# Step sizes as four side-by-side products, then transposed; the first state in two halves of heads

**Profiler page.** The page is one execution under the profiler, slowest core; times in us unless marked ns, Lnnn a source line. Parts: engine busy times, 40 slices in busy tenths (PEclk is TensorE's granted clock), DMA queues, the critical chain, the costliest instruction groups (busy, mean ns, idle before and its releaser), DMA issues.

```text
span 484.3 us, 7367 instructions
## 1 busy us (share of the span) xinstructions
PE 444.2 (92%) x2539; PEld 321.4 (66%) x2539; DVE 311.1 (64%) x840; ACT 217.8 (45%) x432; POOL 200.1 (41%) x238
## 2 busy tenths in 40 slices
PE   7778999899999899999999999979789989999892
PEld 5547588667787676666666679759456746667772
DVE  1888716289989983333333315868796979977685
ACT  2325642696535446333333323111774863563435
POOL 3796597101108692000000003387760337885424
PEclk9999999999999999999999999989999999999997
DMA  7940000400000000222222000000000000000002
GB/s 134 274 101 1 2 1 1 126 2 1 1 1 2 0 0 1 64 64 62 62 64 63 2 0 1 1 0 3 0 1 0 2 0 0 2 0 2 1 0 87
DMA packets 24812, 13.70 MB, mean 28 GB/s; under 512 B 7100, under 2 KB 24392, under 8 KB 24776
## 3 DMA queue, kind: packets, MB, share of 16 engines
q1 hardware_dynamic: 24776, 13.24, 10.6%
HBM read 12.18 MB, written 1.05 MB: 27 GB/s over the span
## 4 chain that ended last, share of the span: by engine, by line
PE 60%; DVE 17%; ACT 6%; POOL 6%; issue 5%; DMA 2%; SPq 1%; ACTq 0%; POOLq 0%; DVEq 0%
PE ps L1963 6%; PE ps L1925 5%; PE ps L1967 5%; DVE arena_b L1484 3%; PE ps L1764 3%; PE ps L1757 3%; PE ps L2015 3%; PE ps L1821 3%; PE ps L1811 3%; DVE arena_a L1345 2%; PE ps L1803 2%; PE ps L1898 2%; PE ps L1641 2%; PE ps L2160 2%; DVE bn L1188 2%
## 5 line engine op out<-in xcount | busy, mean ns | idle before, releaser
L604 POOL TENSOR_SCALAR rstd<-mv 128x4 f32<-128x4 f32 x32 | 7.8, 243 | 199.8 <-issue 106.9
L1392 DVE TENSOR_TENSOR arena_a<-ps,arena_b 128x320 f32<-128x320 f32 (+1 forms) x64 | 31.4, 491 | 67.1 <-PE ps L1967 53.4
L960 ACT ACTIVATE arena_b<-ps 128x320 f32<-128x320 f32 (+1 forms) x64 | 27.9, 436 | 58.9 <-PE ps L1963 58.7
L1963 PE MATMUL ps<-arena_b,arena_a 128*128 128x320 f32 x128 | 46.1, 444 | 2.0 <-DVE arena_a L1392 1.1
L607 POOL TENSOR_TENSOR rstd<-rstd,mhalf 128x4 f32<-128x4 f32 x32 | 34.8, 1088 | 2.5
L1196 DVE TENSOR_SCALAR x_tok<-x_tok,mv,rstd 128x128 f32<-128x128 f32 x72 | 26.0, 423 | 12.9 <-POOL rstd L607 12.2
L1963 PEld LDWEIGHTS ps<-arena_b,arena_a 128*128 128x128 f32 x128 | 22.9, 190 | 16.4 <-issue 7.1
L1967 PE MATMUL ps<-arena_b,arena_a 128*128 128x320 f32 x96 | 33.7, 433 | 0.0
L1291 DVE SCALAR_TENSOR_TENSOR arena_a<-arena_a 128x128 f32<-128x128 f32 x126 | 33.3, 342 | 0.0
L1186 DVE TENSOR_TENSOR x_tok<-ps,x_tok 128x512 f32<-128x512 f32 x20 | 13.7, 684 | 25.5 <-PE ps L1764 15.1
L1188 DVE BATCH_NORM_STATS2 bn<-x_tok 128x6 f32<-128x128 f32 x128 | 27.9, 281 | 1.1
(11 more groups left out here) (289 smaller groups left out, 1081.2 us busy)
## 6 DMA issues: line engine op xcount, KB each, us to landing
arena_a<-in_L_ffn_w SPq DMA_DIRECT2D x16, 192.0 KB, 2.8
arena_a<-in_L_ffn_w SPq DMA_DIRECT2D x8, 224.0 KB, 2.4
x_tok<-in_L_attn_x SPq DMA_DIRECT2D x4, 256.0 KB, 6.9
arena_a<-in_L_ffn_w SPq DMA_DIRECT2D x32, 32.0 KB, 2.5
out<-x_tok SPq DMA_DIRECT2D x4, 256.0 KB, 2.3
arena_a<-in_L_ffn_w SPq DMA_DIRECT2D x2, 256.0 KB, 6.2
arena_a<-in_L_attn_W_q SPq DMA_DIRECT2D x1, 512.0 KB, 5.1
arena_a<-in_L_attn_W_k SPq DMA_DIRECT2D x1, 512.0 KB, 6.4
```

Of the source, the lines that this page charges most:

```text
L960: a.activation(esil[dst, n % 2, :], ps[src, 4 + n % 2, 0:HALF_SLOTS], ACT.Silu).then_inc(s_sil, 1)
L1392: v.tensor_tensor(eh[r, e % 2, j, HALF_SLOTS * hb:HALF_SLOTS * (hb + 1)], ps[r, (6 if full else 4) + m % 2, 0:HALF_SLOTS], esil[r, m % 2, ...
L1963: te.matmul(ps[:, 4 + n % 2, 0:HALF_SLOTS], ew13[e % 2][:, at:at + P], rhs, start=True, stop=True).then_inc(s_eh1, 1)
```

**Starting point.**

- median of 3: 485.29 us (484.56 to 485.85)
- profiled execution: 486.02 us, span 484.3 us, granted clock 0.99
- TensorE busy, whole span: 92%
- 358.0 to 372.3 us (projections begin): TensorE 14.03, VectorE 8.93, ScalarE 6.88 us busy of 14.30
- 372.3 to 391.6 us (taps, z, decays): TensorE 19.07, VectorE 18.70, ScalarE 16.02 us busy of 19.30
- 391.6 to 452.0 us (scan): TensorE 57.84, VectorE 48.73, ScalarE 29.35, GpSimd 41.58 us busy of 60.40

**Computes.**

```python
zxbcdt = u @ W_in.T                      # 128 -> 644 columns
z, xBC, dt = ...                         # 256, 384, 4 columns
dt = jax.nn.softplus(dt + dt_bias)       # one step size per token and head
xBC = _silu(causal convolution of 4 taps of xBC + conv_b)
x, Bm, Cm = ...                          # 256, 64, 64 columns
A_cum = jnp.cumsum(A * dt)               # decays, A = -exp(A_log)
Y_diag = einsum(Cr, Br, exp(segsum(A*dt)), x*dt)
states = einsum(decay to the end, Br, x*dt); Y_off = einsum(Cr, states, exp(A_cum))
y = (Y_diag + Y_off + x * D) * _silu(z)
y = y * lax.rsqrt(jnp.mean(y * y) + EPS) * norm_w
return y @ W_out.T
```

**Modification.** The 16 products become four, one per chunk, with 32 columns of the weights as the stationary operand (the step sizes are the last four of them) and 512 tokens moving. Each writes its own 32 partitions of one bank. ScalarE copies the bank to SBUF, and TensorE transposes it in four pieces, so that tokens are partitions again. The first x product of chunk 1 comes ahead of the B and C convolution, and one block of taps moves ahead of the wait for the step sizes. The first state is computed as two products of 128 columns, for two heads each, into the lower and upper 64 partitions, and is copied out in two pieces.

```diff
         # ScalarE
-            raw_out(1)
+            raw_out(1, (0,))
+            act.wait_ge(s_dtp, 1)
+            a.activation(dtT, ps[:, 7, :], ACT.Copy).then_inc(s_dtT, 1)
+            raw_out(1, (1,))
...
-                    a.activation(state[0:NSTATE, b % 2], ps[0:NSTATE, 6, 0:D_INNER], ACT.Copy).then_inc(s_st, 1)
+                    for k in range(2):
+                        ins = a.activation(state[0:NSTATE, b % 2, P * k:P * (k + 1)],
+                                           ps[NSTATE * k:NSTATE * (k + 1), 6, 0:P], ACT.Copy)
+                    ins.then_inc(s_st, 1)
         # VectorE
             taps(0, 0)
             taps(0, 1)
+            taps(1, 0)
...
-            dve.wait_ge(s_dtp, 1)
-            link(v.tensor_tensor(d_v, ps[:, 7, 0:64].rearrange("p (t h) -> p t h", h=N_HEADS3), head4(hd[:, 1, :]), ALU.add))
+            dve.wait_ge(s_dtp, 2)
+            by_chunk = ps[:, 7, :].rearrange("p (i c x) -> p c i x", c=NC, x=32)[:, :, :, 32 - N_HEADS3:]
+            link(v.tensor_tensor(d_v.rearrange("p (c i) h -> p c i h", i=CT), by_chunk,
+                                 hd[:, 1, :].unsqueeze(1).unsqueeze(1).broadcast_to([P, NC, CT, N_HEADS3]), ALU.add))
             v.scalar_tensor_tensor(out=d_n, in0=d_v, scalar=-1.0, in1=d_v, op0=ALU.mult, op1=ALU.min).then_inc(s_sp1, 1)
-            taps(1, 0)
+            taps(1, 1)
...
-            taps(1, 1)
             for k in range(3):
                 taps(2, k)
         # TensorE
-            def project_dt(c):
-                pe.wait_ge(s_xT, 6 * NC + c + 1)
-                for t in range(CT * c, CT * (c + 1)):
-                    mm = te.matmul(ps[:, 7, N_HEADS3 * t:N_HEADS3 * (t + 1)], xTt(t), wT[:, W3IN + 640:W3IN + 644],
-                                   start=True, stop=True)
-                if c == NC - 1:
-                    mm.then_inc(s_dtp, 1)
+            def project_dt():
+                pe.wait_ge(s_xT, 6 * NC + NC)
+                for c in range(NC):
+                    mm = te.matmul(ps[32 * c:32 * (c + 1), 7, :], wT[:, W3IN + 612:W3IN + 644],
+                                   xT[:, CHUNK * c:CHUNK * (c + 1)], start=True, stop=True)
+                mm.then_inc(s_dtp, 1)
+
+            def transpose_dt():
+                pe.wait_ge(s_dtT, 1)
+                for i in range(CT):
+                    mm = te.transpose(ps[:, 7, P * i:P * (i + 1)], dtT[:, P * i:P * (i + 1)], ident[:])
+                mm.then_inc(s_dtp, 1)
...
-                te.matmul(ps[0:NSTATE, 6, 0:D_INNER], b_tok[:, b % 2], xend[:, b % 2], start=True, stop=True
-                          ).then_inc(s_stp, 1)
+                for k in range(2):
+                    mm = te.matmul(ps[NSTATE * k:NSTATE * (k + 1), 6, 0:P], b_tok[:, b % 2],
+                                   xend[:, b % 2, 2 * k:2 * k + 2, :], start=True, stop=True)
+                mm.then_inc(s_stp, 1)
...
             x_transpose(6, 2)
+            project_x(1, (0,))
+            x_transpose(6, 3)
             conv_bc(0)
-            x_transpose(6, 3)
-            project_x(1, (0,))
-            project_dt(0)
+            project_dt()
             project_x(1, (1,))
-            project_dt(1)
             project_x(2, (0,))
-            project_dt(2)
+            transpose_dt()
             project_x(2, (1,))
-            project_dt(3)
             project_x(2, (2,))
```

More of the change, by code:

```diff
@@ L335, in build @@
         gts = carve(B, 19776, 2, 2, P)
+        dtT = carve(B, 17408, CHUNK)
         (d_v, d_n, d_l, d_dt, d_a) = (carve(B, 20560 + 64 * k, NT, N_HEADS3) for k in range(5))
@@ L351, in build @@
         s_hd = sem("ssd_head_constants_loaded")
+        s_dtT = sem("step_sizes_by_channel_ready")
         s_cum = sem("ssd_tile_decays_in_psum")
@@ L1013, in z_out, with raw_out @@
                                  ACT.Silu).then_inc(s_sz, 1)
-            def raw_out(c):
-                for k in range(3 if c == 2 else 2):
+            def raw_out(c, blocks=None):
+                for k in blocks or range(3 if c == 2 else 2):
                     act.wait_ge(s_xp, 2 * c + (c == 3) + k + 1)
```

**Predicted.** The prediction took VectorE and then ScalarE, not TensorE's throughput, as the path where the change acts. First state about 2.9 us earlier plus some 0.8 us in the scan made about 3.7 us: 481.6 us, range 480.0 to 483.9.

**After the run.** Change in run time: -0.83%.

The changed kernel takes 481.64 us (median of 4, 480.98 to 482.73) beside 485.13 us (median of 4) for the kernel before: a ratio of 0.9917, 95% interval 0.9894 to 0.994. The profiled execution took 480.98 us, with a span of 479.3 us.

The account below looks back on a forecast made before the run.

Parts of the forecast that it names:

- the overlap of quarters: Step-size products on TensorE: four 32-column products assumed to run side by side, as 64-column pairs do at 61 ns per record.
- the sooner start: Before the scan's first state: VectorE's sum of the step sizes starts about 1.6 us earlier than 372.30.
- VectorE would gain up to 4.4 us: Before the scan: 1.6 + 2.85 us for VectorE; ScalarE gains 1.6 plus about 1.3, so the first state starts 2.9 earlier.
- the path does not run through TensorE's throughput: Where the change acts, before the scan's first state: the path runs through VectorE and then ScalarE.
- The block of taps: VectorE, before the step sizes: about 2.85 us of taps move into its idle 4.48 us, shortening the path.
- The halved first state: In the scan: halving 0.62 us gives perhaps 0.2 us per sequence, TensorE setting the pace in about half; some 0.8 us.
- The way to slower: Two-piece state copy delays ScalarE's decays about 0.2 us per sequence, quarters do not overlap: about 487 us; slower 0.04.

**Why the prediction was right.**

The prediction was 481.6 us (480.0 to 483.9); 481.64 us was measured.

**The main cause** is that the four step-size products run side by side on TensorE. Together they take 1.07 us; made to write the same 32 partitions, one after another, they take 3.62 us, and then the stretch from VectorE's first tap operation (its convolution of x) to the scan's first state takes 31.13 us in place of 29.04 (32.02 before). Side by side, they let VectorE's sum of the step sizes start 8.42 us into the stretch, not 10.17, and so ScalarE's Exp, and everything that ScalarE moves behind it, 1.76 us sooner. The prediction took the overlap of quarters from halves seen elsewhere in the kernel (61 ns per record of 64 columns, 123 ns at full width) and priced the sooner start at 1.6 us. Here the quarters gained 3.62 / 1.07 = 3.4 times. By the Trainium skill, "TensorEngine Tiling (Array Packing)", Theoretical Speedup, a small dimension of at most 32 gives up to 4 times; the trace agrees.

One rival to this stands untested: that the order of the products pays. Before, the 16 small ones were strewn between the x products. In one block they would end, by an estimate from their rows (four groups of 0.95 us, the first 4.08 us into the stretch in the run that brought them back), near 7.9 us, about as early as the sum now starts, with TensorE's work as long as before. No run shows what that order alone would bring.

**ScalarE, not VectorE, limits the gain, and TensorE is close behind it.** The prediction said that VectorE would gain up to 4.4 us, but the first state only 2.9. VectorE ended its taps 23.58 us into the stretch where it had ended at 28.14, 4.56 us sooner, and the first state came 2.98 us sooner: 1.76 us from the earlier Exp and the 1.25 us that ScalarE had waited for the last taps, less 0.03 us. The terms and their sum held.

The prediction also said that the path does not run through TensorE's throughput, and that holds only narrowly. The regrouping cut TensorE's busy time in the stretch from 30.23 to 28.44 us, and its second convolution of B and C starts 9.14 us into the stretch, not 10.93: 1.79 us sooner, about as much as the Exp. In the kernel after, TensorE's products wait once ahead of the first state, 0.27 us for ScalarE, and ScalarE then waits 1.01 us for TensorE's product of z:

```profile
379.48 0.63 PE L2152 MATMUL ps<-ident,arena_b 128*128 128x128 f32 x4 [0.27 <-ACT arena_b L1040]
...
383.62 0.60 ACT L1014 ACTIVATE arena_a<-ps 128x512 f32<-128x512 f32 x1 [1.01 <-PE ps L2139]
```

With the new products and the old order of taps the Exp came 0.69 us sooner still, but this copy of z only 0.47 us; TensorE's products waited for nobody there, and ScalarE waited longer for it:

```profile
383.13 0.60 ACT L1014 ACTIVATE arena_a<-ps 128x512 f32<-128x512 f32 x1 [1.25 <-PE ps L2139]
```

So, by these rows, the sooner Exp would have brought little of its 1.76 us if TensorE had not been done sooner by as much. The prediction did not price that; that the two go together was luck, and no run has the one without the other.

**The block of taps (four VectorE operations) moved into the idle time counts for little by itself.** The prediction listed it first, at 2.85 us, as one of two things that shorten the path, and did not say what each brings alone. With the new order and the 16 small products, VectorE was through its taps 2.66 us sooner and the stretch shrank by 1.07 us, since ScalarE's Exp came no sooner. With the new products and the old order of taps it shrank by 2.55 us. Together it is 2.98 us, not the sum of 3.62: with the products alone the Exp starts even 0.69 us sooner than in the whole change, because VectorE turns to the step sizes at once, and the moved block of taps gives up that lead and wins back ScalarE's wait at the end. Put on top of the products, the move of the taps is worth 0.43 us.

**The halved first state** was priced at 0.2 us in each sequence where TensorE sets the pace, some 0.8 us. The scan fell from 59.54 to 58.75 us, and with the first state whole again it took 59.57 us. The chain of work passes through the first state in five of eight sequences, and four of the five stretches behind them got shorter by 0.17 to 0.21 us.

**The way to slower did not come.** It asked for quarters that do not overlap, and for ScalarE's decays to suffer from a copy in two pieces. With the products one after another, the stretch still was 0.89 us shorter than before, and in all four kernels with the two copies the scan took 58.75 or 58.76 us, shorter than with one.

Sum: 2.98 + 0.79 = 3.77 us in the trace, 3.7 us predicted, 485.13 - 481.64 = 3.49 us between the medians. The 0.43 us of the tap order are smaller than what repeated times resolve; the lengths of the stretches carry that part.

**What to carry to other kernels.**

Products that move only a few columns each are worth turning round, so that these columns are the stationary operand and the products run side by side in column groups of one bank, when something waits for the last of them: here 16 products in four groups of 0.95 us became four that take 1.07 us together, which cost a copy and four transposes and still paid. Before idle time of an engine is filled, look at who waits behind that engine: VectorE's 4.48 us of idle time could be filled by 2.85 us of work for a gain of only 1.07 us, because ScalarE's start hung on the event that ended the idle time, not on VectorE's amount of work. Two cures of the same wait do not add up; take the length of the stretch with each alone.

**What the runs showed of the hardware.**

Two of VectorE's multiply-adds take three times as long as the others, in every one of these kernels. From the timeline of the kernel after:

```profile
373.11 4.47 POOL L727 TENSOR_TENSOR arena_a<-tri,arena_b 128x1024 f32<-128x1024 f32 x2 [13.81 <-DVE arena_b L1531]
...
373.53 5.38 DVE L1492 SCALAR_TENSOR_TENSOR arena_b<-arena_a,cols,arena_b 128x510 f32<-128x510 f32 x3
```

and from its chain of work:

```profile
373.53 2.29 DVE arena_b L1492
375.84 2.29 DVE arena_b L1492
378.16 0.75 DVE arena_b L1492
```

The slow two, 2.29 us each (373.53 to 378.13), fall together with GpSimd's two decay matrices (373.11 to 377.58); the same operation takes 0.75 us right after. I had not expected about 3 us of VectorE to go there, nor that they go there whatever the order of the taps: the matrices start when the step sizes are ready, and some block of taps always lies beneath them. No run here moved the matrices away, so the link is by coincidence in time alone, but the coincidence repeats: in the scan of the same trace VectorE's tensor_scalar over 128x512 takes 1.82 us at 390.46, beside another decay matrix (389.61 to 392.00), and 0.54 us in the blocks of taps. It fits what the Trainium skill states in "GPSIMD Engine Reference", section Specifications: GpSimd's SBUF interfaces are shared with VectorE, with contention for VectorE instructions in a 2-port mode or with two SBUF inputs. The multiply-adds read two tensors from SBUF.
